# Layer 1 adds 25 pairs of weighed rows on VectorE before TensorE sums them, and ScalarE takes each step's exponential ahead of the normalized rows

### Which function is being tuned?

```
h  = max(layernorm(x), 0)
Wh = einsum('nf,hfo->hno', h, W)
e  = leaky_relu(f_src[:, :, None] + f_dst[:, None, :], 0.2)      # two scores of a node, products with Wh
attn = softmax(where(adj > 0, e, NEG_INF))
x  = x + transpose(einsum('hnm,hmo->hno', attn, Wh))
```

### Which lines change?

The change has two parts.

**Pairs in layer 1.** `PAIRS` gives the number of slot pairs by the number of slots of a tile: 4 pairs for 15 slots, 2 for 8, 7 and 6, 1 for 5 and 4, none below: 25 pairs in the layer. For a pair VectorE weighs both rows as before and then adds the second row to the first, in place (new L1392, 128x512). TensorE sums one row for the pair. A step's slots become *units*, pairs first and single slots behind; `weighed` and `summed` now count units, so both entries of a pair come free with the one sum. The added operation waits until VectorE's own weighings have been written (`pair.wait`). The operations of norm and shifted are put in after each of the three operations of a pair. Layer 2 has no pairs.

**The exponential, layers 1 and 2.** ScalarE's loop starts at round 0 and takes `exp(l, r)` between `node_ht` and `new_h` of round r, where it took `exp(l, r - 1)` at the start of the next round. In the instruction stream this swaps the exponential of step s with the normalized rows of step s-3.

```
+PAIRS = {1: 0, 2: 0, 3: 0, 4: 1, 5: 1, 6: 2, 7: 2, 8: 2, 15: 4}
+def units(l, t):
+    pairs = PAIRS[SLOTS[t]] if l == 1 else 0
+    return [(2 * k, 2) for k in range(pairs)] + [(k, 1) for k in range(2 * pairs, SLOTS[t])]
+def units_ahead(l, s):
+    return sum(len(units(i, t)) for i in range(1, l + 1) for t in (ORDER if i < l else ORDER[:s]))
...
-            e.wait_ge(S["summed"], (l - 1) * TOTAL + n)
+            e.wait_ge(S["summed"], units_ahead(l, s) + max(i for i, (first, _) in enumerate(units(l, ORDER[s])) if first <= k) + 1)
...
-            e.wait_ge(S["weighed"], (l - 1) * TOTAL + FIRST[s] + k + 1)
-            e.matmul(p_num[s % 3].rearrange("p (a o) -> p a o", a=2), ident, halves(GB[:, BASE[l, s] + k, :])[:, :, 0:HALF],
-                     start=k == 0, stop=k == SLOTS[ORDER[s]] - 1).then_inc(S["summed"], 1)
+            e.wait_ge(S["weighed"], units_ahead(l, s) + n + 1)
+            e.matmul(p_num[s % 3].rearrange("p (a o) -> p a o", a=2), ident, halves(GB[:, BASE[l, s] + of[n][0], :])[:, :, 0:HALF],
+                     start=n == 0, stop=n == len(of) - 1).then_inc(S["summed"], 1)
...
         for l in (1, 2):
-            for r in range(1, NT + 6):
-                if r - 1 < NT:
-                    exp(l, r - 1)
+            for r in range(NT + 6):
                 if l == 2 and 0 <= r - 2 < NT:
                     elu(r - 2)
...
                 if 0 <= r - 4 < NT:
                     node_ht(ORDER[r - 4], (l + 1) * NT + r - 4)
+                if r < NT:
+                    exp(l, r)
                 if 0 <= r - 3 < NT:
                     new_h(l, r - 3)
...
+            for k, size in units(l, ORDER[s]):
+                if size == 1:
+                    weighed(k).then_inc(S["weighed"], 1)
+                    yield
+                else:
+                    pair(weighed(k))
+                    yield
+                    pair(weighed(k + 1))
+                    yield
+                    pair.wait()
+                    e.tensor_tensor(row(k), row(k), row(k + 1), ALU.add).then_inc(S["weighed"], 1)
+                    yield
```

More of the change, by code:

```diff
@@ L678, in scores_of, with sums @@
             last.then_inc(S["proj"], 1)
-        def sums(l, s, k):
-            i = l * NT + s
-            if k == 0:
+        def sums(l, s, n):
+            i, of = l * NT + s, units(l, ORDER[s])
+            if n == 0:
                 if l == 1 and s < 3:
@@ L711, in tensor @@
                     node_tr(ORDER[r - 4], (l + 1) * NT + r - 4, None if l == 1 else WO[(r - 4) % 2])
-                n = SLOTS[ORDER[r - 1]] if r - 1 < NT else 0
+                n = len(units(l, ORDER[r - 1])) if r - 1 < NT else 0
                 for k in range(max(n, 4)):
@@ L863, in elu @@
         def elu(s):
-            e.wait_ge(S["summed"], TOTAL + FIRST[s + 1])
+            e.wait_ge(S["summed"], units_ahead(2, s + 1))
             if s >= 2:
@@ L1351, in normalized, with weigh, row, weighed @@
             yield
-        def weigh(l, s, k):
+        pair = Steps(e, S["pair_step"])
+        def weigh(l, s):
             j, n, NH, u = weights_of(l, s)
[L1355 to L1358, removed]
+            def row(k):
+                return halves(GB[:, BASE[l, s] + k, :])[:, :, 0:HALF]
+            def weighed(k):
+                both = row(k).rearrange("p a (h o) -> p a h o", o=D // NH)
+                p = u[:, k, :].rearrange("p (a h) -> p a h", a=2).unsqueeze(3).broadcast_to([P, 2, NH // 2, D // NH])
+                e.wait_ge(S["normalized"], j + 1)
+                return e.tensor_tensor(both, both, p, ALU.mult)
+            for k, size in units(l, ORDER[s]):
[10 more added lines that the diff above has]
+                    yield
         def finish(l, s):
             x, num = X[:, ORDER[s], :], p_num[s % 3]
-            e.wait_ge(S["summed"], (l - 1) * TOTAL + FIRST[s + 1])
+            e.wait_ge(S["summed"], units_ahead(l, s + 1))
             if l == 1:
@@ L1387, in vector @@
                 go(nz)
-                for k in range(SLOTS[ORDER[r - 1]] if on else 0):
-                    weigh(l, r - 1, k)
+                for k, _ in enumerate(weigh(l, r - 1) if on else none):
                     go(nrm, 2)
```

### What does the profiler show before the change?

One profiled execution on the slowest core, in us unless ns is written; L12 is line 12 of the kernel. 1 busy time (PEld: TensorE's weight loads), 2 busy tenths in 40 slices (PEclk: granted clock), 3 DMA queues, 4 the chain that ended last, 5 costly groups with the idle time before them and its releaser, 6 DMA issues.

```text
span 1270.0 us, 12232 instructions
## 1 busy us (share of the span) xinstructions
PE 926.5 (73%) x2854; PEld 500.0 (39%) x2854; DVE 862.3 (68%) x2786; ACT 394.6 (31%) x1200; POOL 684.2 (54%) x648
## 2 busy tenths in 40 slices
PE   3985979999076477639999998478878853747774
PEld 1332433444055355514555556234344431313332
DVE  3867699920386898718787875188889963747563
ACT  3552656632032143312323223133344440101110
POOL 4043413373677777347777500477775007777773
PEclk9987989999588699979999999787788965868888
DMA  9999967622776788546577501365775015656662
GB/s 360 374 350 357 329 254 294 222 72 73 231 240 192 231 282 251 173 142 187 164 201 209 160 33 42 100 188 163 208 212 166 34 51 152 177 142 180 183 183 85
DMA packets 81446, 242.73 MB, mean 191 GB/s; under 512 B 16931, under 2 KB 19395, under 8 KB 77275
## 3 DMA queue, kind: packets, MB, share of 16 engines
q0 software_dynamic: 47488, 144.09, 40.0%
q1 hardware_dynamic: 33882, 97.82, 21.0%
HBM read 203.00 MB, written 53.64 MB: 202 GB/s over the span
## 4 chain that ended last, share of the span: by engine, by line
PE 30%; DVE 25%; POOL 14%; DMA 12%; issue 12%; ACT 5%; POOLq 1%; SPq 0%; ACTq 0%
POOL arena L1067 10%; PE psum L666 9%; PE psum L689 8%; PE psum L625 6%; DVE arena L1358 4%; DVE arena L1299 4%; PE psum L735 3%; DMA arena<-T,arena 3%; DMA arena<-XV,arena 2%; ACT arena L781 2%; DVE arena L1178 2%; DMA arena<-in_L_gnn_a 2%; DMA arena<-in_adj 2%; DVE arena L1116 2%; PE psum L603 2%
## 5 line engine op out<-in xcount | busy, mean ns | idle before, releaser
L1067 POOL DMA_INDIRECT arena<-T,arena x476 | 514.2, 1080 | 365.4 <-issue 179.1
L689 PE MATMUL psum<-arena,misc 128*128 128x512 f32 x476 | 255.8, 663 | 65.4 <-DVE arena L1358 65.4
L666 PE MATMUL psum<-arena 128*128 128x264 f32 (+1 forms) x832 | 223.2, 414 | 46.9 <-ACT arena L781 46.9
L625 PE MATMUL psum<-arena 128*128 128x512 f32 (+1 forms) x416 | 198.3, 619 | 30.4 <-ACT arena L794 17.3
L666 PEld LDWEIGHTS psum<-arena 128*128 128x128 f32 (+1 forms) x832 | 164.2, 202 | 124.8 <-ACT arena L781 72.5
L603 PE MATMUL psum<-misc,arena 128*128 128x128 f32 (+1 forms) x520 | 88.0, 295 | 142.5 <-ACT arena L765 80.4
L1358 DVE TENSOR_TENSOR arena<-arena 128x512 f32<-128x512 f32 x238 | 161.2, 685 | 1.8
L765 ACT ACTIVATE arena<-arena 128x512 f32<-128x512 f32 x104 | 84.7, 815 | 245.9 <-DVE arena L1275 229.2
L689 PEld LDWEIGHTS psum<-arena,misc 128*128 128x128 f32 x476 | 95.4, 212 | 155.8 <-issue 122.3
L603 PEld LDWEIGHTS psum<-misc,arena 128*128 128x128 f32 (+1 forms) x520 | 65.5, 151 | 194.1 <-ACT arena L765 91.7
L735 PE MATMUL psum<-arena 128*128 128x512 f32 (+1 forms) x208 | 117.3, 716 | 17.8 <-ACT arena L778 17.8
(11 more groups left out here) (137 smaller groups left out, 990.0 us busy)
## 6 DMA issues: line engine op xcount, KB each, us to landing
arena<-in_adj SPq DMA_DIRECT2D x25, 1663.5 KB, 8.5
T<-arena SPq DMA_DIRECT2D x75, 260.0 KB, 3.5
arena<-T,arena POOLq DMA_INDIRECT x476, 3.8
T<-arena SPq DMA_DIRECT2D x25, 256.0 KB, 2.7
XV<-arena SPq DMA_DIRECT2D x25, 256.0 KB, 2.3
PW<-arena POOLq DMA_DIRECT2D x5, 1024.0 KB, 8.5
arena<-in_x SPq DMA_DIRECT2D x1, 3072.0 KB, 17.4
XV<-arena SPq DMA_DIRECT2D x1, 3072.0 KB, 21.4
```

The costliest lines, as they stand in the source:

```text
L625: last = e.matmul(p_own[which][0:n, :], HT[t % 2][:, k, 0:n], W0[which][:, k, :], start=k == 0, stop=k == 3 and which == 0)
L666: last = e.matmul(p_wh[0:n, a, :], ht[:, k, 0:n], WL[l][:, k, a, :], start=k == 0, stop=k == 3)
L689: e.matmul(p_num[s % 3].rearrange("p (a o) -> p a o", a=2), ident, halves(GB[:, BASE[l, s] + k, :])[:, :, 0:HALF], start=k == 0, stop=k == ...
L1067: e.indirect_dma_start(GB[:, BASE[l, s] + k, 0:ROW], None, dr["T"][l], bass.IndirectOffsetOnAxis(ap=(IDP if l else IDX)[:, t, k:k + 1], ax ...
```

### How fast was the old version?

| | |
|---|---|
| median of 3 runs | 1275.97 us (1273.11 to 1277.37) |
| profiled execution, its own time | 1273.54 us |
| its span | 1270.0 us |
| granted TensorE clock, mean | 0.874 of 2.4 GHz |
| busy: TensorE, VectorE, ScalarE, GpSimd | 73%, 68%, 31%, 54% of the span |

### What happened to the run time?

Run time went down by 2.3%.

The changed kernel takes 1245.99 us in the median of 4 runs (1243.5 to 1247.79), the kernel before beside it 1275.79: a ratio of 0.9766, 95% interval 0.9738 to 0.9794, or 29.8 us less. The forecast was 1253 and 23 us less, its range 1244 to 1262.

A forecast was written before the change was run, and what follows sets the result against it. TensorE was taken to bound layer 1; in layer 2 VectorE had most to do. Gains of 12.5 and 10.5 us took 1273.5 to 1250.5 us; with the median 2.4 us above, 1253 us, range 1244 to 1262.

The forecast's parts named there:

- Which engine bounds which layer: Layer 1 is bound by TensorE, VectorE has slack; in layer 2 VectorE has most to do, its exponential waits cost time.
- The price of an add: Layer 1: each of the 25 adds costs VectorE 0.66 us, bounds 0.6 and 0.85; TensorE stays the bound.
- the walk: Step-by-step forecast of layer 1 from round 10: it ends about 651.1 us instead of 653.61; 11.2 us gained behind it.
- The gathers before step 9: Layer 1: gathers hold step 9's time, so eight sums removed before it (6.9 us) give nothing there.
- The shared port: Layer 1: adds with two SBUF inputs slow GpSimd's gathers, 1.0 us later at most; 0.5 us put in.
- This needs the second part of the change: Layer 1: with the old exponential order VectorE waits 1.75 us per large round, 16.6 us to TensorE's 15.4.
- The exponential in layer 2: Layer 2: moving the exponential ahead of the store's wait gains 10.5 us of 18.5 waited: 5.5 by round 12, 5.0 later.
- The first reason: Layer 2: step 9's gather lets VectorE pass only 0 to 1.7 us sooner, not 6; 0.8 us taken.
- A: Rival: gathers don't bind, both layers' terms come in full, 40 us, 1236 us; chance 7%.
- B: Rival: VectorE or the gathers become layer 1's bound, which gives 5 to 10 us, 1256 to 1260 us; chance 17%.
- C: Rival: layer 2's exponential wait only moves, still behind elu and copies; 6 us gained there, 1257.5 us; chance 14%.
- D: Rival: TensorE's clock falls in layer 1 as it waits for pairs; slower, 1282 us at clock 0.80; chance 4%.

The follow-up runs named there:

- the 44 pairs: Changed kernel with 44 pairs in layer 1 where it has 25: 1249.63 us, ratio 0.9803.

### Why was the prediction right, and where it was short?

**Which engine bounds which layer: right.** Layer 1 took its gain from removed sums and none from the exponential alone (257.1 us), layer 2 its gain from the exponential alone (229.2 us, 13.2 less).

**The price of an add: right.** Taken as 0.66 us, measured 0.58 and 0.64. Round 10 takes 15.96 us where the walk had 16.0; rounds 11 and 12 take 14.64 us where it had 14.9. TensorE's two rounds (649.19 to 656.40, then 8.21) are 15.4 us in the first pair, and 15.55 in later ones, where a round of three units takes 7.34 us and not 7.21. For VectorE's rounds of five and four slots the text has 15.2 us; its own figures (5.80 us for three slots, 0.66 for each more and for each add) give 14.9. That TensorE keeps the bound by 0.2 us there was thus put too low.

**The gathers before step 9: right,** and shown by taking eight pairs back. My walk had 2.5 us gained by the end of round 10; it was 3.7, of which 1.2 is the gather that came earlier after the layer's start (75.3 for 76.5 us), a difference of the size that other profiles show (76.3 in the kernel before again, 75.8 in the changed one again, 75.6 to 77.2 in the rest with the tile at step 9). From step 9's first use on, the walk is right to 0.2 us: its four pairs at 636.1, 639.3, 641.4 and 643.3 and the end at 651.1 are 634.1, 637.3, 639.3, 641.3 and 649.2 in the trace, all 1.9 to 2.1 us earlier as is that first use (626.86 for 628.78). Behind round 10 the walk had 11.2 us and the trace has 10.4. Layer 1 was taken at 12.5 us, computed at 13.7 and measured at 14.1. So the 1.2 us that I took off the computed value came in part, 0.8 us, and luck made up for it: 1.2 of the 14.1 us are the earlier gather. Without it they are 12.9.

**The shared port: no loss.** I took 0.5 us for it. The 54th gather starts 72.6 to 74.8 us behind the first in the five profiles with adds before step 9 and that tile there, and 73.1 to 74.4 us in the five without: no loss shows. Over the whole of layer 1 the mean of a gather is 1.078 to 1.098 us in the four profiles without adds and 1.097 to 1.107 in the eight with 17 to 44 of them, so a loss of about 0.01 us a gather isn't ruled out; it doesn't grow from 25 adds (1.099) to 44 (1.103). The rule as I quoted it lacks a condition. By the Trainium skill (SBUF — State Buffer, "Who interferes with whom") a VectorE operation with two SBUF inputs contends only with a GpSimd operation that reads SBUF, and the section infers that generating a DMA's descriptors is not of that kind; that the adds hold up no gather for their whole length agrees with it. Whether the weighings hold gathers up is left open, as no run here took them away. Two readings speak for it: in layer 1 of the kernel before, the 21 gathers of over 1.25 us ran for 63% of their time beside a weighing, the other 98 for 31%, and in layer 2 the mean gather went from 1.087 to 1.119 us once VectorE stood less.

**"This needs the second part of the change": wrong.** The step said that in the old order VectorE would wait 1.75 us in every large round and two rounds would cost it 16.6 us. I carried a wait over as if it were work. Pairs alone gave a layer 1 of 244.3 us, 2.5 over the changed kernel's, and 1.9 of that is the later gather; so the second part is worth 0.6 us there as far as these two profiles tell. The step's other half, that with the second part "nothing is left of the wait", is wrong too: in the changed kernel VectorE waits for the exponential 7 times behind step 9, 4.7 us, in rounds where it has slack. Neither entered the sum.

**The exponential in layer 2: the mechanism right, the size not.** Taken at 10.5 us, it was 14.1. The first reason held: the gather of step 9 gave back all but 1.1 us (0.8 forecast) of what was gained ahead of it, and VectorE stood 4.82 us for it, where a wait of 1 to 4 us had been forecast. The second failed: "the exponential still stands behind elu and the transposes' copies" was to leave waits from round 12 on, 0.9 us short at round 12 and 1.2 behind. The timeline of the changed kernel at round 12:

```profile
889.58 0.60 ACT L882 ACTIVATE arena<-psum 128x512 f32<-128x512 f32 x1 [8.59 <-PE psum L703]
...
891.74 0.69 DVE L1403 SCALAR_TENSOR_TENSOR arena<-psum,arena 128x512 f32<-128x512 f32 x1
891.79 0.22 ACT L795 ACTIVATION_READ_ACCUMULATOR arena<-psum 128x1 f32 x1
891.88 0.24 ACT L845 ACTIVATE arena<-arena 128x24 f32<-128x24 f32 x1
892.34 0.18 DVE L1358 TENSOR_REDUCE arena<-arena 128x4 f32<-128x24 f32 x1
```

The last copy ends and the exponential runs as VectorE begins the round with L1403, so L1358 finds its weights without a wait. The sums of round 10 ended 96.2 us behind the layer's start (elu at 889.58), where before it was 100.2 (908.30) and my walk had 97.1. They began 3.0 us sooner, as the walk had it (874.90, 81.5 us behind the layer's start, for 892.67 and 84.5). But I let them take the 15.6 us that they had taken, and they took 14.64, at a granted clock of 0.89 for 0.84 over them: that is the 0.9 us between 96.2 and 97.1. L1358 starts 99.0 us behind the layer's start; L1344 did so at 106.2, 7.2 us later, and I had taken 5.5. From there to the end of the layer 6.9 us more are gained, where 5.0 were taken: of the 6.2 us of waits, of which 1.2 were to stay, next to nothing is left (0.6 us in the whole layer). So the term was short by 1.7 us up to round 12 and by 1.9 behind it. The clock's part in this is read from two profiles and not shown by a run of its own.

**The rest of the distance.** 23 us were forecast; there are 28.2 between the spans, 30.0 between the profiled executions' own times and 29.8 between medians. The layers explain 5.2 of the missing 6.8 us (1.6 in layer 1, 3.6 in layer 2). The rest is what an execution takes beside its span, 1.8 us less in these two, for which the forecast had no term. The spread of layer 2 blurs this. With the old order layer 2 is 242.4 us in the profile I worked from, and 245.5 and 247.8 in the two others with that order; the changed one's is 228.3 to 231.1. I worked from the shortest of the three; its execution, 1273.54 us, was 2.3 us below its kernel's median, and the other two were the longest of theirs. That the spread comes from TensorE's clock, which in layer 2 falls at other places in each execution and makes transposes, copies and so the exponential late, is argued from the waits for the exponential, not shown. They are 18.8 us at 242.4, 20.8 at 245.5 and 23.1 at 247.8, and so follow the lengths; the granted clocks over that layer, 0.80, 0.78 and 0.79 in the same order, don't. With the new order they do in five profiles: 0.84 at 228.0 and 228.3 us, 0.83 at 229.2, 0.82 at 229.4 and 0.81 at 231.1; which of the two causes the other, no run tells.

**The rivals.** A (40 us, the gathers don't bind) is out by the waits at step 9. B did not come, though the 44 pairs show how near it was. C (over 8 us of waits for the exponential left in layer 2) is out by the 0.6 us; its picture, that waits only move, holds for layer 1 with the exponential alone. D did not come: TensorE waited for pairs in round 10, 0.80 and 1.18 us, and its clock stayed at 1.00. The timeline there:

```profile
634.21 1.10 PE L703 MATMUL psum<-arena,misc 128*128 128x512 f32 x2 [0.80 <-DVE arena L1392]
635.14 1.05 PE L679 MATMUL psum<-arena 128*128 128x264 f32 x4
637.38 1.13 PE L703 MATMUL psum<-arena,misc 128*128 128x512 f32 x2 [1.18 <-DVE arena L1392]
```

The 44 pairs test D harder. There TensorE waits 15 times for an add between 640 and 765 us, 0.58 to 2.54 us each, and the clock stays at 1.00 (columns as in the earlier trace rows):

```profile
640.00:765.00 125.00, 107.81 (x392) 67.04 (x390) 121.09 (x404) 39.17 (x176) 65.65 (x58) 1.00 0.52 151
```

Rival D's rule, that waits between matmuls bring the clock down (the Trainium skill, TensorE: Matmul & The Clock Gate, "HAM oscillation"), is thus not seen at work in layer 1 from round 10 on; that longer waits would bring the clock down is not ruled out.

### What carries over to other kernels?

Where two engines alternate as the bound, read each stage by itself, and before counting removed work ask what feeds it: work taken away ahead of a fixed event (here the 54th gather) gives next to nothing, at most 0.5 us here, and the same work behind it nearly all (10.4 of 11.2 us). A wait on an engine with slack is not work; it shrank from 21.6 to 10.1 us here when the engine got busier, so it must not be added to new work there. In an in-order queue, look at what stands ahead of a short operation that another engine needs: with a store's wait of 2 to 3 us in front of a 0.2 us exponential, moving the exponential gained 14.1 us in one layer and one more buffer 9.8.

### What was not expected of the hardware?

An add with both operands in SBUF costs VectorE 0.58 to 0.64 us though its record is 0.686 us. The timeline shows why: with a small operation behind it, the next record starts 0.60 us after the add's start, some 0.08 us before the add's record ends. And the length of one layer of the same instructions moved by 5.4 us between executions (242.4 to 247.8) where VectorE waited for a chain through TensorE, and by 3.1 us, 228.0 to 231.1, where it waited for that chain 0.6 to 2.5 us in all.
